# Moving the copy of a tile's y and the softplus steps in ScalarE's order of a selective scan

## What was changed

In tiles 1 to 3 ScalarE copies the y of the tile before after the ninth decay (n = 8) instead of the fifth (n = 4). In tiles 0 to 2 the three softplus steps for the next tile come after the decays n = 4, 5 and 6 instead of 5, 6 and 7. Everything else stays.

```diff
                 if m + 1 < MT:
-                    if n in (5, 6, 7):
-                        soften(m + 1, n - 5)
+                    if n in (4, 5, 6):
+                        soften(m + 1, n - 4)
                     if n == 12:
                         copy_dtu(m + 1)
                     if n == 13:
                         make_skip(m + 1)
                 if m == 0 and n == 2:
                     make_skip(0)
-                if m > 0 and n == 4:
+                if m > 0 and n == 8:
                     copy_y(m - 1)
```

## What the kernel has to compute

```python
dt = jax.nn.softplus(jnp.einsum('bsr,dr->bsd', dt_r, dt_proj_w) + dt_proj_b)
A = -jnp.exp(A_log)

def step(h, inp):
    dt_t, B_t, C_t, u_t = inp
    dA = jnp.exp(dt_t[:, :, None] * A)
    h = h * dA + (dt_t * u_t)[:, :, None] * B_t[:, None, :]
    y = jnp.einsum('bdn,bn->bd', h, C_t)
    return (h, y)
...
y = jnp.transpose(ys, (1, 0, 2)) + u * D_param
y = y * jax.nn.silu(z)
return jnp.einsum('bsd,ed->bse', y, out_proj_w)
```

## The kernel as it stood

| | |
|---|---|
| time before, median of 3 runs | 274.02 us (269.7 to 281.05) |
| profiled execution: time, span of its slowest core | 270.73 us, 269.2 us |
| spans of the 8 cores | 265.3 to 269.2 us |
| PE busy | 223.9 us (83%) |
| VectorE busy | 184.3 us (68%) |
| ScalarE busy | 131.3 us (49%) |
| GpSimd busy | 115.3 us (43%) |
| scans (L1600), 60 | 68.3 us, 1200 ns each; idle before them 9.5, of which 8.9 until a decay (L1549) |
| decays (L1549), 64 | 43.4 us, 714 ns each |
| products with C (L1295), 30 | 70.0 us, 2361 ns each; idle before them 3.8 |
| sums of y (L1372), 240 | 34.0 us |
| turning of y (L1390), 12, four a tile | 1.8 us |

### Its profile

One profiled execution on the slowest core, in us unless ns is written; L12 is line 12 of the kernel. 1 busy time (PEld: TensorE's weight loads), 2 busy tenths in 40 slices (PEclk: granted clock), 3 DMA queues, 4 the chain that ended last, 5 costly groups with the idle time before them and its releaser, 6 DMA issues.

```text
span 269.2 us, 5349 instructions; the slowest of 8 cores (265.3 to 269.2 us)
## 1 busy us (share of the span) xinstructions
PE 223.9 (83%) x1842; PEld 173.2 (64%) x1842; DVE 184.3 (68%) x319; ACT 131.3 (49%) x218; POOL 115.3 (43%) x120
## 2 busy tenths in 40 slices
PE   7599769886969896889879898849886996898984
PEld 7486657654645455578859743439765975777863
DVE  1476765487973136449787293379987996999962
ACT  2343432645025864154432365697739638576510
POOL 4560021320000002113021160679999997999940
PEclk9899968999998999879999999797999799799999
DMA  5999987000000000000000000695000000000002
GB/s 142 298 269 282 297 306 232 17 0 1 2 0 2 0 2 0 0 2 1 2 0 1 0 2 5 148 290 189 1 2 2 1 2 0 4 0 2 2 0 78
DMA packets 9145, 17.42 MB, mean 65 GB/s; under 512 B 1744, under 2 KB 3792, under 8 KB 9120
## 3 DMA queue, kind: packets, MB, share of 16 engines
q1 hardware_dynamic: 8448, 17.01, 21.6%
q10 hardware_dynamic: 672, 0.09, 0.3%
HBM read 16.54 MB, written 0.56 MB: 64 GB/s over the span
## 4 chain that ended last, share of the span: by engine, by line
PE 47%; DVE 20%; issue 11%; ACT 10%; POOL 6%; DMA 2%; DVEq 2%; ACTq 0%; SPq 0%; POOLq 0%
PE psum L365 6%; PE psum L1372 6%; PE psum L491 5%; DVE store_linear L1600 4%; PE psum L1308 4%; DVE store_scores L906 4%; PE psum L1356 4%; POOL store_emb_w L1295 3%; ACT store_w L1549 3%; PE psum L372 3%; PE psum L1405 3%; PE psum L359 2%; DMA x_rows<-given_x 2%; PE psum L480 2%; ACT store_emb_w L679 2%
## 5 line engine op out<-in xcount | busy, mean ns | idle before, releaser
L1600 DVE TENSOR_TENSOR_SCAN store_linear<-store_w,psum 128x512 f32<-128x512 f32 x60 | 68.3, 1200 | 9.5 <-ACT store_w L1549 8.9
L1295 POOL TENSOR_TENSOR store_emb_w<-store_linear,store_scores 128x1024 f32<-128x1024 f32 x30 | 70.0, 2361 | 3.8 <-DVE store_linear L1600 3.3
L742 POOL TENSOR_TENSOR rstd<-mean_var,eps 128x2 f32<-128x2 f32 x14 | 2.8, 198 | 105.7 <-DVE mean_var L709 105.7
L1549 ACT ACTIVATE store_w<-store_emb_w,decay_rate 128x510 f32<-128x510 f32 x64 | 43.4, 714 | 9.6 <-DVE store_linear L1600 9.6
L1372 PE MATMUL psum<-ident,store_emb_w 128*128 128x128 f32 x240 | 34.0, 291 | 1.7 <-POOL store_emb_w L1295 1.7
L1372 PEld LDWEIGHTS psum<-ident,store_emb_w 128*128 128x128 f32 x240 | 28.8, 150 | 4.5 <-issue 2.5
L1356 PE MATMUL psum<-store_w,store_emb_w 32*128 32x128 f32 (+1 forms) x384 | 20.4, 303 | 8.3 <-DVE store_linear L1600 7.4
L1356 PEld LDWEIGHTS psum<-store_w,store_emb_w 32*128 32x128 f32 (+1 forms) x384 | 17.4, 203 | 12.5 <-issue 12.3
L491 PE MATMUL psum<-store_scores 32*128 32x256 f32 x256 | 19.3, 416 | 5.1 <-DVE store_scores L906 2.0
L365 PE MATMUL psum<-store_w,store_feats 128*128 128x256 f32 x96 | 22.5, 393 | 0.0
L679 ACT ACTIVATE store_emb_w<-psum 128x1024 f32<-128x1024 f32 x12 | 11.9, 1022 | 18.1 <-PE psum L491 18.1
(11 more groups left out here) (177 smaller groups left out, 392.5 us busy)
## 6 DMA issues: line engine op xcount, KB each, us to landing
store_scores<-c_rows SPq DMA_DIRECT2D x8, 512.0 KB, 10.7
store_emb_w<-given_emb_w SPq DMA_DIRECT2D x3, 1024.0 KB, 17.7
store_emb_w<-given_emb_w SPq DMA_DIRECT2D x1, 1536.0 KB, 20.1
store_w<-given_w SPq DMA_DIRECT2D x2, 512.0 KB, 8.9
in_w<-given_in_proj SPq DMA_DIRECT2D x1, 1024.0 KB, 14.7
store_w<-given_w SPq DMA_DIRECT2D x1, 1024.0 KB, 11.0
row_vectors<-given_rows SPq DMA_DIRECT2D x2, 384.0 KB, 11.1
x_rows<-given_x SPq DMA_DIRECT2D x2, 256.0 KB, 4.8
```

The lines of the kernel that those rows point to most:

```text
L1295: pool.tensor_tensor(seen[q % NS][:], state[q % NH][:], c_pair(q), ALU.mult)\
L1549: act.activation(by_element(decay[s % ND][:])[:, :, 1:T], by_element(dt[m % 2][:])[:, :, 1:T], ACT.Exp, scale=keep.decay_rate[:, m * N + S ...
L1600: dve.tensor_tensor_scan(state[s // 2 % NH][:, n % 2, :], decay[s % ND][:], inflow_view(s), 0.0, ALU.mult, ALU.add).then_inc(state_ready, 1)
```

## Expected

Several engines in turn (GpSimd, VectorE, and TensorE in program order) were taken to hold the last layer's scans. Terms 0 - 2 + 2.1 + 1.8, given as about +1.5 us on the profiled 270.7, made 272.2 us, range 268.5 to 277.

## On the chip

The edit cost 1.0% of the run time.

The kernel with the change took 274.02 us (median of 6 runs, 273.0 to 275.63). Against the kernel before on the same chip its time is 1.0104 of it, with a 95% interval of 1.0058 to 1.0149: slower by about 1%, within 2% but clear of noise. The profiled executions took 273.84 us after and 270.73 us before.

What follows compares the result with a forecast made beforehand.

Steps and rivals of the forecast that it cites:

- the scans' waits for decays: Tiles 1 and 2: scans' waits of 1.52 and 0.93 us, and another 0.61 in tile 2, go with the earlier copy.
- Tile 1: Ninth state's inflow queues behind the new tile's first sum; scans gain 2 us, then stop for it: about even.
- Tile 2: The inflow of the ninth state is queued ahead of the copy, so about 2 us stay won.
- Tile 3: No wait to win; the late copy puts the seventh scan at 248.4 instead of 246.3: 2.1 us lost.
- The clock's term: Longer stops of tiles 1 and 3 may slow an inflow from 1.17 to 2.09 us: 0.9 us each.
- Its way to a clearly slower kernel: Three stops throttle TensorE, sums hold GpSimd's buffers, some 2 us a tile: 277 us; slower by over 2%: chance 0.14.

## Looking back

### Why the kernel became slower, and where the prediction held

**The main cause.** The kernel became slower by 1% because in the last tile the late copy of y holds up an inflow that the scans need at once, and because TensorE's granted clock falls behind the stop (tiles and states are counted from 0, so the last tile is tile 3). The copy of y now comes after the ninth decay, and TensorE, in program order, stands still until it is there: 3.73 us in tile 1, 2.35 us in tile 2 and 3.13 us in tile 3. In tile 3 nothing had waited for decays behind the copy, so there was nothing to win, and the inflow of states 6 to 9 stands behind the copy. That tile takes 18.7 us on three cores, and 17.9 to 18.0 us on five, from its first scan to the first half-length scan, instead of 14.0. With the copy of the last tile alone put back after the fifth decay, it takes 14.0 us again. The whole stretch of scans, 79.2 to 80.4 us with the change, is then 75.2 to 75.6 us on three cores and 76.4 to 76.5 us on three others, all below the 76.7 to 76.8 of before.

**Up to half of that is the clock.** Windows of TensorE's granted clock, kernel after, core 6, behind the stop of tile 1, then in the stop and behind it in tile 3 (time, busy time of PE, PEld, DVE, ACT, POOL, clock, DMA share, GB/s):

```profile
204.60:209.70 5.10, 5.06 (x52) 4.41 (x52) 1.59 (x2) 1.54 (x3) 4.92 (x3) 0.67 0.02 3
...
241.90:245.00 3.10, 0.01 (x1) 0.04 (x1) 2.76 (x3) 2.32 (x5) 3.10 (x2) 0.72 0.00 0
245.00:250.50 5.50, 5.50 (x50) 4.78 (x50) 2.13 (x3) 1.20 (x2) 2.58 (x2) 0.53 0.01 3
```

The same place in the kernel before, core 3, and TensorE's work there:

```profile
244.20:249.70 5.50, 5.44 (x75) 4.89 (x76) 5.50 (x6) 4.10 (x7) 5.27 (x4) 1.00 0.01 3
```

```profile
244.26 0.63 PE L1390 MATMUL psum<-ident,store_y 128*128 128x128 f32 x4 [0.84 <-ACT store_y L1497]
...
247.38 1.16 PE L1356 MATMUL psum<-store_w,store_emb_w 64*128 64x128 f32 x16
```

A clock of 0.53 means that TensorE ran at the lower of the two levels, 1.2 GHz, for nearly all of the window; 1.00 is the upper, 2.4 GHz. What stands between the two rows above, the turning of y, the inflow and tile 3's first sum with the transposes ahead of it, took 5.5 us instead of 3.1. With TensorE kept busy by twenty useless transposes during the stop (core 1 of that kernel, behind the stop):

```profile
243.00:248.50 5.50, 5.48 (x76) 4.92 (x77) 3.48 (x4) 1.68 (x3) 2.98 (x3) 1.00 0.00 0
```

the clock stayed up, and tile 3 took 16.4 us on all eight cores. So of the 4.7 us that tile 3 lost on three cores, half, some 2.4 us, is the clock and 2.4 the late copy itself; of the 3.9 to 4.0 us lost on the other five, 1.5 to 1.6 us is the clock.

**Point by point.** The prediction had three terms by tile and one for the clock.

- It said that the scans' waits for decays would go. They went, all but 0.25 us. It put all of them down to the late copy, though; the moved softplus steps alone take away the second of them in each tile (below).
- Tile 1: it said about even, and 0.9 us for the clock. Measured +1.2 us. About even held: on one core of a later run, with the stop as long (3.65 us) but the clock at 1.00 behind it, this part took 30.7 us, as before. So the 1.2 us are the clock.
- Tile 2: it said 2 us won. Measured 2.8 us won between state 8 of tile 1 and state 0 of tile 3 on core 6; on the three cores whose clock fell there too, 1.3 us.
- Tile 3: it said 2.1 us lost to the late copy and 0.9 us to the clock, 3.0 in all. Measured +4.7 us on three cores, which is 2.4 and 2.4, and +3.9 to 4.0 on five. The late copy was priced about right. The clock's term is the step that missed. It was priced by one inflow, 2.09 us for 1.17, but the low clock lasted over what was queued behind that inflow too: against core 6, the kernel with the clock kept up gains 1.4 us ahead of state 6 and another 1.0 us behind it. TensorE's queue did not catch up: its last inflow ended 0.28 us ahead of the half-length scans, which had waited 0.9 us for it.
- The sum was also added up wrongly. Its terms, 0, -2, +2.1 and +1.8, make +1.9 us, and the text said about +1.5. Measured +3.2 us in this stretch on core 6 and +3.1 between the profiled executions. That the measured time lies in its range is in part luck: tile 2 won 0.8 us more than forecast and tile 3 lost 1.7 more.
- It was counted from the profiled 270.7 us, below the median of 274.02 us that the table of before gives. So 272.2 us reads as a small gain on that median, though a small loss was argued. Against the 271.2 us that the ratio implies, it is a loss of 0.4%, and 1.0% was measured.
- Its way to a clearly slower kernel, all three stops throttling TensorE, did not occur on every core: on five cores two of three stops did, and on three cores all three. Those three cores had the longest stretch, 80.4 us.

**What the prediction did not see.** The change is two changes whose effects do not add up. With the softplus steps alone moved, the kernel took 0.984 of before (0.971 to 0.996) and the stretch 73.7 to 74.0 us instead of 76.75: the scans no longer wait 0.61 us for a decay and 0.43 us for the logarithm in each of tiles 1 and 2. With the copy alone moved, the stretch stayed at 76.7 us on seven cores: 4.1 us won up to tile 3, 4.0 lost in it. Together they came to 79.9 us. The softplus steps moved ahead put one more decay between dt and the copy of tile 1, which made TensorE's stop 3.73 us instead of 3.04. Behind the longer stop the clock fell on all eight cores, behind the shorter one on one of eight, and that core's stretch was 79.4 us. So in these runs it is the low clock from tile 1 on, more than the longer stop itself, that makes the two parts together slow. With the copy of tile 1 one decay sooner the stop was 3.05 us and the clock stayed up there on all eight cores, but it then fell behind the 2.35 us of tile 2, and the stretch was 79.8 us. The last section says on which cores it falls there.

### What to carry to other kernels

When an instruction is moved back on an engine that has time, look at what the engine that waits for it has queued behind that wait, tile by tile: with the copy alone moved, the scans won 3.4 us between state 8 of tile 1 and tile 3, and lost 4.0 us in tile 3, where nothing had waited for a decay and the needed inflow stood behind the wait. Price a stop of TensorE by its length and by a low clock over the work queued behind it, not over one instruction: here 1.5 to 2.4 us in one tile, not 0.9. Test the parts of such a change apart: here one part alone won 1.6%, and the two together lost 1%.

### What the runs showed of the hardware

The length of a stop does not settle alone whether the granted clock falls behind it. In the same execution, behind the same stop of 2.35 us in tile 2, core 6 and core 1 show:

```profile
226.80:231.80 5.00, 4.93 (x66) 4.55 (x66) 4.43 (x5) 2.48 (x4) 5.00 (x4) 1.00 0.01 3
```

```profile
226.40:231.80 5.40, 5.40 (x59) 5.11 (x59) 3.38 (x4) 2.21 (x4) 4.62 (x4) 0.74 0.00 0
```

In tile 1, a stop of 3.04 to 3.13 us left the clock at 1.00 on 15 of 16 cores (the copy alone moved, and the copy one decay sooner) and brought 0.66 on the sixteenth. A stop of 3.73 us brought 0.67, and one of 3.65 us left it at 1.00 on one core. These two cores, the first from the kernel with the copy alone moved (core 5), the second from the one with tile 3's inflow ahead of the copy (core 0):

```profile
202.50:207.50 5.00, 4.79 (x51) 4.43 (x52) 2.28 (x3) 1.91 (x3) 5.00 (x3) 0.66 0.02 3
```

```profile
215.50:221.50 6.00, 5.95 (x80) 5.41 (x81) 3.75 (x4) 2.35 (x4) 5.57 (x4) 1.00 0.01 3
```

A stop of 2.52 us in tile 3, with the copy alone moved, was followed by an inflow of 1.86 us and a clock of 0.69.

In tile 2 the clock's fall goes with when the stop comes. The whole change and three of its variants (tile 3's copy put back, TensorE kept busy in tile 3, tile 3's inflow ahead of the copy) have the same stop of 2.35 us there. On the 28 of their cores counted here, the clock fell behind it on the 13 whose state 8 of tile 1 had started 31.7 to 31.9 us after the first scan, and on none of the 15 where it had started 31.9 to 32.3 us after it. With tile 1's copy one decay sooner that scan starts after 30.1 us and all that follows comes sooner too, and the clock fell on all eight cores.

The Trainium skill, in "TensorE: Matmul & The Clock Gate", section "What's actually happening", describes two states of the clock and an activity monitor whose window runs free of the program, so that it depends on where in the window the work falls when the clock changes. By that account two cores with the same stop can differ, and the windows and the 28 cores above agree with it; no run here moved a stop in time and nothing else.
